# The products of tokens and expert weights: eight VectorE operations between chunks in place of eight on GpSimd

**Profiler page.** One profiled execution on the slowest core, in us unless ns is written; L12 is line 12 of the kernel. 1 busy time (PEld: TensorE's weight loads), 2 busy tenths in 40 slices (PEclk: granted clock), 3 DMA queues, 4 the chain that ended last, 5 costly groups with the idle time before them and its releaser, 6 DMA issues. The chain is left out here.

```text
span 14075.8 us, 275963 instructions
## 1 busy us (share of the span) xinstructions
PE 12332.1 (88%) x107090; PEld 3976.9 (28%) x107090; DVE 6405.0 (46%) x15436; ACT 11351.5 (81%) x14143; POOL 1511.3 (11%) x1561
## 2 busy tenths in 40 slices
PE   4579999999998999999999989998877698997999
PEld 2322222222222322222222222222111233333333
DVE  5664544445454544545454444431100544442665
ACT  0069999999999999999999999999998466665333
POOL 1110000000000000001000000000000000000554
PEclk7689999999999999999999999999999798897999
DMA  0000000000000000000000000000000000001232
GB/s 18 10 12 9 7 11 11 8 13 8 9 7 11 11 7 10 10 7 8 13 9 9 6 11 11 8 9 6 4 1 4 10 18 13 18 13 35 59 75 56
DMA packets 551536, 201.72 MB, mean 14 GB/s; under 512 B 515931, under 2 KB 525382, under 8 KB 550214
## 3 DMA queue, kind: packets, MB, share of 16 engines
q1 hardware_dynamic: 550214, 183.48, 6.2%
HBM read 123.79 MB, written 59.85 MB: 13 GB/s over the span
## 5 line engine op out<-in xcount | busy, mean ns | idle before, releaser
L1287 ACT ACTIVATE probs<-ring 128x898 f32<-128x898 f32 (+1 forms) x11200 | 9309.5, 941 | 489.8 <-PE ring L1238 440.4
L1222 PE MATMUL acc<-probs,v 128*5 128x449 f32 x44800 | 5360.5, 546 | 723.6 <-ACT probs L1287 576.4
L1238 PE MATMUL ring<-qt,kt 32*128 32x449 bf16 (+1 forms) x22400 | 2276.8, 363 | 164.8 <-ACT probs L1287 158.3
L1238 PEld LDWEIGHTS ring<-qt,kt 32*128 32x128 bf16 (+1 forms) x22400 | 645.2, 91 | 4566.8 <-ACT probs L1287 3818.7
L1917 ACT ACTIVATE ca_probs<-ca_ring 128x1024 f32<-128x1024 f32 (+4 forms) x1744 | 1267.7, 781 | 599.9 <-PE ca_ring L1862 412.7
L1222 PEld LDWEIGHTS acc<-probs,v 128*5 128x5 f32 x44800 | 727.5, 85 | 2148.7 <-issue 2081.4
L2327 ACT ACTIVATE moe_gate<-moe_ps_a 128x512 f32<-128x512 f32 (+1 forms) x672 | 368.5, 551 | 657.2 <-PE moe_ps_b L2288 653.9
L634 POOL TENSOR_TENSOR arena<-arena,hm 128x392 f32<-128x392 f32 x512 | 440.3, 890 | 3455.3 <-DVE arena L731 3455.3
L1862 PE MATMUL ca_ring<-ca_qkt 128*128 128x512 bf16 (+4 forms) x3488 | 770.7, 337 | 16.0 <-ACT ca_probs L1917 14.4
L1884 PE MATMUL ca_acc<-ca_probs,ca_v 128*17 128x512 f32 (+4 forms) x6976 | 745.2, 503 | 30.8 <-issue 30.2
L2287 PE MATMUL moe_ps_a<-moe_f,moe_w_all 64*64 64x512 f32 (+3 forms) x1792 | 657.5, 582 | 40.0 <-DVE moe_hid L2224 19.0
(11 more groups left out here) (341 smaller groups left out, 11951.0 us busy)
## 6 DMA issues: line engine op xcount, KB each, us to landing
moe_spread<-shares SPq DMA_DIRECT2D x48, 1024.0 KB
ca_x<-seq SPq DMA_DIRECT2D x16, 800.0 KB, 5.7
w_x<-tokens SPq DMA_DIRECT2D x512, 12.2 KB
tokens<-arena SPq DMA_DIRECT2D x512, 12.2 KB
w_x<-padded SPq DMA_DIRECT2D x512, 12.2 KB
padded<-arena SPq DMA_DIRECT2D x512, 12.2 KB
x<-seq SPq DMA_DIRECT2D x8, 800.0 KB, 6.3
moe_x<-x SPq DMA_DIRECT2D x8, 800.0 KB, 9.6
```

The lines of the kernel that those rows point to most:

```text
L1222: ins = mm.matmul(acc[32 * h:32 * h + D + 1, 0:WIDTHS[qb]], v[b % 2][0:keys_of(t), t, 4 * hg + h, :], probs[0:keys_of(t), h % 2, 0:WIDTHS[ ...
L1238: ins = mm.matmul(ring[0:keys_of(t), n % RING, h % 2, 0:WIDTHS[qb]], kt[s % 2][rows, t * P:t * P + keys_of(t)], qt[s % 2][rows, qb * WIDE: ...
L1287: sc.activation(pb[n % PROBS][0:keys_of(t), :, 0:width], ring[0:keys_of(t), n % RING, :, 0:width], ACT.Exp).then_inc(exp_done, 1)
```

**Old kernel.**

- median of 3 runs: 14069.25 us (14062.4 to 14074.49)
- profiled execution, its own time: 14077.95 us
- span of its trace: 14075.8 us
- experts stage, first to last `moe_ps_b` matmul: 12986.7 to 14067.7 us
- VectorE busy, 12960 to 14075: 682.10 us
- TensorE busy, the same stretch: 1050.22 us
- GpSimd busy, the same stretch: 560.03 us

**Task.**

```python
flat = _rmsnorm(x, ln2_w).reshape(-1, Cx)
probs = jax.nn.softmax(flat @ router_w.T, axis=-1)
tp, ti = jax.lax.top_k(probs, TOPK)
tp = tp / (jnp.sum(tp, axis=-1, keepdims=True) + 1e-09)
weights = jnp.sum(tp[..., None] * jax.nn.one_hot(ti, NE, dtype=flat.dtype), axis=1)
out = jnp.zeros_like(flat)
for e in range(NE):
    hh = jax.nn.silu(flat @ w1[e].T) * (flat @ w3[e].T)
    out = out + weights[:, e:e + 1] * (hh @ w2[e].T)
return x + out.reshape(Bx, Tx, Cx)
```

**Change tried.** The GpSimd function is gone. The same eight multiplications are events of their own on VectorE: one after the `hid` product of each of the chunks 4 to 11 of a block, for the next block. For the first block all eight stand ahead of the first chunk. The waits (for `f`, for the block that last read the buffer, and for the broadcast) are made once, before the first of the eight, now by VectorE.

```diff
-    events += [("spread", 0), ("scaled", 0)]
+    events += [("spread", 0)] + [("scaled", 0, e) for e in range(M_CHUNKS - 4)]
...
                 if k == 0 and nb + 1 < B * BLOCKS:
                     events.append(("spread", nb + 1))
-                if k == 4 and nb + 1 < B * BLOCKS:
-                    events.append(("scaled", nb + 1))
                 events.append(("up", nb, k))
+                if k >= 4 and nb + 1 < B * BLOCKS:
+                    events.append(("scaled", nb + 1, k - 4))
...
-                def scaled(nb):
-                    b, q = divmod(nb, BLOCKS)
-                    width = width_of(nb)
-                    pool.wait_ge(side_out, START + out_of("xt", b, q))
-                    if nb > 1:
-                        pool.wait_ge(up_ready, START + CHUNKS * (nb - 1))
-                    pool.wait_ge(spread_loaded[nb % 2], START + 16 * (nb // 2 + 1))
-                    for e in range(E):
-                        pw.tensor_tensor(fe[nb % 2][C:P, e, 0:width], spread_[nb % 2][C:P, e, 0:width], f[b % 2][C:P, q * QW:q * QW + width],
-                                         ALU.mult).then_inc(fe_ready, 1)
-                    pool.wait_ge(fe_ready, START + E * (nb + 1))
-
-                does = {"rms": rms, "scaled": scaled}
+                does = {"rms": rms}
...
+                def scaled(nb, e):
+                    b, q = divmod(nb, BLOCKS)
+                    width = width_of(nb)
+                    if e == 0:
+                        dve.wait_ge(side_out, START + out_of("xt", b, q))
+                        if nb > 1:
+                            dve.wait_ge(up_ready, START + CHUNKS * (nb - 1))
+                        dve.wait_ge(spread_loaded[nb % 2], START + 16 * (nb // 2 + 1))
+                    v.tensor_tensor(fe[nb % 2][C:P, e, 0:width], spread_[nb % 2][C:P, e, 0:width], f[b % 2][C:P, q * QW:q * QW + width],
+                                    ALU.mult).then_inc(fe_ready, 1)
```

More of the change, by code:

```diff
@@ L2236, in add @@
                     v.tensor_tensor(target, target, halves[:, :, 1, :], ALU.add).then_inc(added, 1)
-                does = {"rms": rms, "scale": scale, "xt": xt, "logits": logits, "most": most_, "pick": pick, "wt": wt, "up": up, "add": add}
+                does = {"rms": rms, "scale": scale, "xt": xt, "logits": logits, "most": most_, "pick": pick, "wt": wt, "up": up, "scaled": scaled, "add": add}
                 for kind, *which in timeline:
```

**Outcome.** Slower: a run takes 1.0% more time than it did.

The changed kernel takes 14217.2 us (median of 4 runs, 14204.47 to 14222.83) against 14068.92 us for the kernel before: a ratio of 1.0101, 95% interval 1.0089 to 1.0113. It is slower by 148 us, where 3 us and a range up to 14,115 were forecast.

What follows compares the result with a forecast made beforehand. The prediction took TensorE's pace to bound the experts stage's 56 blocks. Plus 30 us lost, minus 25 for interference and a 2 us gain at the start gave about plus 3: 14,072 us, range 14,030 to 14,115.

Steps and rivals of the forecast that it cites:

- 0.6 each back to back, 4.8 us per block: Full blocks of the experts stage: estimated VectorE time of the eight added 64x512 multiplications.
- I estimate 3 us lost per image: Router chunks: VectorE holds about 0.8 us more per slot and hid products come late, costing 3 us per image.
- 1 to 2: 128-wide block: 1 to 2 us lost, its chunks being shorter than the added operation plus hid.
- Nothing lost: Clean blocks: one addition overruns the 0.35 us gap by about 0.3 us, which the 1.38 us gap takes back.
- Minus 25: Picks, over seven images: 25 us gained by removing the interference of GpSimd's multiplications with VectorE's 128x200 operation.
- 3 to 4 us per image: Picks, back to back with hid: most of VectorE's excess time from interference lies on the path, 3 to 4 us.
- 2 us at the start: Start of the experts stage: a gain of 2 us.
- The slower rival: VectorE waits in order for the broadcast weights, which GpSimd did alone: 14,110 us; slower by over 0.2% had chance 0.27.

**Why the prediction was wrong.**

**The main cause.** The added time of the eight products in VectorE's queue made TensorE wait in the router blocks, those that also hold work of the next image's router, and in the narrow block of 128 tokens. With the same operations, waits and order but only 8 of 512 columns per product the kernel took 14084.86 us instead of 14217.2; with 256 columns 14142.4, about the middle. The second image of the changed kernel lost 13.6 us in its five router blocks and 4.65 us in its narrow one. Over the experts stage TensorE's direct waits for VectorE went from 27 to 76 us, and about a quarter of the stage's 140 us came through TensorE's clock, which was at its lower level more often.

**A product was priced at "0.6 each back to back, 4.8 us per block": wrong, and it was the first step to fail.** The 0.6 was estimated from durations, 0.63 to 0.69 us of a `hid` product; the 0.63 is a mean that has the narrow block's short products in it, and the full ones take 0.69. From start to start 0.6 does hold for products in a row (0.61 us). But a product starts at partition 64 and `hid` at 0. Where they alternate, the product starts 0.72 us after `hid` and the next `hid` 0.72 us after the product. One product adds 0.83 us to the queue (1.44 for the pair, less 0.61 for `hid` alone), 6.6 us per block. With the products over partitions 0 to 127, starting where their neighbours start, the spacing fell to 0.60 us and the kernel to 14147.1 us: 70 of the 148 us, of which some 22 by estimate came through the clock. That it is the start and not the number of partitions rests on the eight products in a row, which ran at 0.61 us on partitions 64 to 127. The Trainium skill says in "VectorE: DVE Perf Modes", section "Two Vector instructions with no wait between them", that an instruction whose operands start in another group of 32 partitions than the last ones is held until every earlier one has finished; the trace agrees, the operations being 0.69 us long and 0.72 apart where held, and 0.61 apart where not.

**"I estimate 3 us lost per image" in the router chunks: wrong by a factor of more than four, and the largest miss.** It was 13.6 us in the second image, though the interference had gone there as well. Over seven images the forecast's loss, these chunks and the narrow blocks together, was 30 us. The forecast did not add up VectorE's work by stretch. In chunks 4 to 11 of a router block each chunk needs 1.44 us for `hid` and its product, and on average 0.57 of a router slot (34 slots over 60 chunks) of about 0.8 to 1.5 us; TensorE gives it 1.57 us in clean chunks (18.79 over 12) and somewhat more where it has router work of its own. That leaves little to catch up with. In the fourth block VectorE ran without a gap for 17 us; in the third it had gaps of up to 2.3 us, waiting for the next chunk's `gate`; that these are TensorE's delays behind VectorE's own late results is argued. Both the `hid` that frees TensorE's buffers and the router's own results came late. With the eight products spread over chunks 1 to 11 the kernel took 14163.95 us, 53 us less, so the crowding was part of it; VectorE's busy time in the second block did not change by this (23.06 against 23.17 us).

**"1 to 2" us lost in the 128-wide block: right in kind, too small.** It was 4.65 us in the second image and 36 us over seven. Its products are for a full block and its chunks are a quarter as wide: 0.72 and 0.32 us on VectorE per chunk, against some 0.8 us for a chunk before. With only these products back on GpSimd the block took 9.45 us again in five of seven images, and the kernel 14175.3 us, 42 us less; some 11 of them came in other blocks, where the clock fell less often.

**"Nothing lost" in a clean block (one without router work), where a short gap's overrun is made up in the long gap: nearly.** It was 0.65 us (18.79 to 19.44). With the products at the neighbours' start partition the block took 18.79 us again, so the reasoning held for the 0.6 us that it assumed.

**"Minus 25" for the interference, "3 to 4 us per image" on the path at the picks, and 2 us at the start: near in size, wrong in place.** The start holds: with GpSimd's products cut to 8 columns and nothing added elsewhere the first block came 1.9 us sooner, and 3.4 us sooner in the changed kernel. That thin kernel took 14053.35 us, 20 us less than before (ratio 0.9987, 0.9978 to 0.9996), where the forecast had 27 with the start. But the picks are not where it came from. The fourth block of an image holds most of them, with an operation stretched to 1.33 us, and it took 19.5 us with the interference and without it, wherever the clock stayed at 1.00. The steady gain was 1.4 us per image, two thirds of it in a block without picks, and three images gained 1.65 us more through the clock: a fourth block of 21.16 us with a granted clock of 0.92 became 19.52 us at 1.00. That the sum came near is in part luck. The Trainium skill describes the interference in "SBUF — State Buffer", section "SBUF: two separate sides", as a lock on a pair of ports held for a whole instruction; the averages here agree with that (1326 ns for an operation that takes 360 to 367 alone), but no row shows a lock as such.

**The slower rival named was the wrong one.** It had VectorE wait in order for the broadcast weights, at 14,110 us. The changed kernel's trace shows no such wait but 11.2 us ahead of the first block, where GpSimd waited for the same transfer before; most of the loss was work in the queue and not such a wait, as the 132 us show that went with the products' columns.

**The clock.** No term of the forecast had it. TensorE's granted clock fell to 0.93 or 0.94 in three router blocks of the second image (0.76 in the narrow one), once, in the stretch looked at, behind a wait of 1.90 us for VectorE. It is a consequence of the queue: with 8-column products it stayed at 1.00 in all but four blocks. Its price can be read from blocks of the same work in one kernel, 27.10 us at 1.00 against 30.32 at 0.89 and 22.70 at 1.00 against 24.35 at 0.93, so about 1.6 us for each fall. The router blocks of the changed kernel had 24 of them and those of the kernel before three, about 34 us of the loss, an estimate. With filler matmuls ahead of TensorE's waits the clock came back in some blocks, but the filler cost more than that gave: 14238.25 us, 21 more.

**What to carry to other kernels.**

Work that an engine does off the path costs little (GpSimd's products 20 us here, by what they slowed), and a fraction of a microsecond of the engine that frees TensorE's buffers can cost much: add up that engine's work by stretch, chunk for chunk with whatever else is placed there, before you move something to it, and not from its share of the span. Price an added operation by its distance from start to start between the neighbours that it will really have; the products that started at another partition than their neighbours cost 0.83 us of VectorE's time each, and 0.61 in a row. Waits that this makes for TensorE are paid again where its clock falls, so read the granted clock block by block. When an engine serves two uses, interleaved operations are best spread over all chunks, and away from the short ones.

**What the runs showed of the hardware.**

- VectorE overlaps the end of an operation with the next one, 0.69 us long and 0.61 apart, while both start at the same partition; where one started at partition 0 and the other at 64 they were 0.72 apart. For the 376 full products between other operations that is about 83 us of VectorE time (376 times 0.22), and it cost 70 us of the kernel's, the clock's part in it.
- A mean granted clock of 0.93 or 0.94 in a block of some 25 us goes with 1.6 us more for the same work, 0.89 with 3.2 us (27.10, 28.73 and 30.32 us at 1.00, 0.94 and 0.89 for one block in three images of one kernel).
- TensorE, VectorE and ScalarE can stop with no releaser in the trace. With the narrow block's products on GpSimd, that block took 14.43 and 16.61 us in two of the images instead of 9.45. The windows of that kernel in the longer of the two (window and its length; busy time of TensorE's matmuls, weight loads, VectorE, ScalarE and GpSimd; clock, DMA share, GB/s) show all three without work while the DMA engines are full with the broadcast and the next load of `x`, and the clock at 0.50 then; its timeline has the idle time, 4.30 us, that ends in "issue":

```profile
13576.00:13578.00 2.00, 0.46 (x8) 0.27 (x6) 0.51 (x2) 0.50 (x2) 2.00 (x3) 0.90 1.18 218
13578.00:13580.00 2.00, 0.00 (x0) 0.00 (x0) 0.00 (x0) 0.00 (x0) 2.00 (x2) 0.50 1.14 256
```

```profile
13580.76 0.70 PE L2317 MATMUL moe_ps_o<-moe_hid,moe_w 128*64 128x128 f32 x4 [4.30 <-issue]
```

  A fetch of instructions that waits behind these transfers would explain it: from 13570 to 13584 the instruction queue moved one packet. It is only argued, and no run isolates it. The Trainium skill says in "Runtime: NRT & Kernel Launch", section "Instruction fetch mechanics", that an engine's instructions are refilled in blocks by DMA while it runs. The kernel with 8-column products on VectorE has an idle time of TensorE of 3.49 us that ends in "issue" in the longer of its two long narrow blocks; its four long blocks cost 12 us. Without them it would be level with the kernel before, and not under it.
